# Row maxima of two of a core's four batch elements taken in one pass over 128 rows

## The chip, the cores and the metric

The kernel runs on all 8 cores of one Trainium2 chip. Each core holds 4 of the 32 batch elements (b = 0 to 3) and computes them alone; the cores exchange nothing. The metric is the device time in microseconds (us) of the slowest core.

## The reference

Input x is 32 elements of 375 tokens by 64 features. One layer with three stages is computed:

1. Token choice: a score per token (x times a vector), the best 187 tokens (NSEL) in order of score, each times the sigmoid of its score.
2. Attention on the normed tokens, 8 heads of width 8. Queries and keys are normed to length 1, multiplied by a scale per head, and a bias is added that depends on the head and on the distance of the two tokens alone (a small MLP of that distance). Softmax, values, output projection, residual.
3. A feed-forward stage with 8 experts of which each token weighs the best 2, residual.

```
attn = einsum('bhld,bhmd->bhlm', qn, kn) * scale
attn = softmax(attn + bias[None], axis=-1)
out  = einsum('bhlm,bhmd->bhld', attn, v)
```

## The kernel before

**Tiling.** The 187 tokens of an element stand in two halves of HALF = 94 and 93 (LQ = 188). The 8 heads stand in two groups g of four, and each head has QW = 32 rows of the 128 partitions, in which its float32 queries and keys are kept as high and low float16 parts. The softmax is computed with keys on the partitions, so the maximum of each query's row is needed first, as one more row of the query operand; for this each logit is computed twice.

**Row maxima.** `row_max(b, n)` (L1251) computes, for one half of the queries and two heads (n = 0 to 7, in the order of `ORDER`), 94 rows of 2 x 187 logits into one of two banks of PSUM (`s1`). It uses two matmuls of 374 columns that accumulate: L1266 brings in the bias (`flip16`, a flipped identity of 96 rows, against `bias_q`, in which the bias rows of all heads lie sheared), and L1268 the product of queries (`qT1`, 128 rows, four heads) and keys. So that two heads can be taken in one matmul, `kT` holds each head's keys in a copy of its own in which the other heads' 96 rows are zero. DVE's `split_max` (L851) then reduces the bank to the negative maxima.

**Logits.** `logits(b, u)` (L1281) computes the transposed logits of two heads: two bias matmuls (L1292) and two matmuls of 188 columns on `kT` and `qT2` (L1296), the latter being the queries with the maximum in them, transposed by `queries_less_max` (L1276). ACT's `exps` (L512) make `P` of them, and `weigh` (L1312) multiplies by the values.

**Where kT comes from.** PE's `transpose_heads(b)` (L1246) turns queries and keys of an element into PSUM. ACT copies the queries (`queries_turned`, L492); the keys' four heads are copied by DVE (`transposed_keys`, L844, heads 0 and 1) and by ACT (`keys_turned`, L500, heads 2 and 3), each 32 partitions by 376.

**Order.** Each engine's program is written out by hand, the elements overlapping: while the softmax of element b runs, the row maxima of b+1 are taken. Semaphores hold it together: `row_max(b, n)` waits for `neg_max` of two steps before (the bank is free), and `t1_out`, `t1_act`, `qT1_out` say that keys and queries are there. Ahead of element 1, DVE computes layer-norm moments of elements 2 and 3 (L744, L747), ACT takes the root (`ln_roots(1)`, L432 and L434), DVE refines and applies it (L754 to L758, L794). `high_weights` (L551, L552) prepares expert weights on ACT.

**DMAs.** SP issues nearly all: the input, the bias rows to a scratch in DRAM (L278, L289) and back sheared (`bias_q` L286, `bias_k` L292), expert weights (L293 to L296), outputs (L306). All go through one queue of SP. ACT issues two at the start (L381, L382).

## Time and profile before

| | us |
|---|---|
| median of 2 runs | 104.23 (102.79 to 105.67) |
| profiled execution, its own time | 102.82 |
| its span (slowest core, core 1) | 101.1 |
| spans of the 8 cores | 99.9 to 101.1 |
| mean granted TensorE clock, by core | 0.988 to 1.000 of full speed |
| PE busy | 90.9 |
| DVE busy | 76.8 |
| ACT busy | 58.2 |
| POOL busy | 22.7 |

The span is the time from the first to the last instruction of a core; the 1.7 us between it and the execution's own time lie around it. PE is TensorE, PEld its weight loads, which run beside the matmuls, DVE is VectorE, ACT ScalarE, SP SyncE. A matmul's recorded duration includes its way through the array: back to back they start closer together than they last, so the cost of one is read from the starts. Of the span, 0 to about 28 us are token choice and first projections, 28 to 76 us attention, and the rest the experts.

### The profile page before, as it was taken

The page shows a single profiled execution, that of the slowest core. Times are in us where ns is not written, and L with a number is a line of the kernel's source. Part 1 is how long each engine was busy: PE and PEld are TensorE (multiplying, and loading weights), DVE is VectorE, ACT ScalarE, POOL GpSimd, SP SyncE. Part 2 cuts the span into 40 slices and gives each one's busy share as a digit, 9 for nine tenths or more (in the row PEclk, how much of TensorE's full clock was granted, in tenths as well). Part 3 has the DMA queues.
Part 4 walks back from the last instruction along what each step waited for, and adds up shares of the span by engine and source line. Part 5 has one row for each costly group of instructions (what it writes and reads, how often), then busy time and mean ns, then how long its engine had stood idle before and what let it go on. Part 6 is the DMA issues. An engine that isn't in the chain of part 4 may idle for free.

```text
span 101.1 us, 2534 instructions; the slowest of 8 cores (99.9 to 101.1 us)
## 1 busy us (share of the span) xinstructions
PE 90.9 (90%) x903; PEld 68.7 (68%) x903; DVE 76.8 (76%) x271; ACT 58.2 (58%) x152; POOL 22.7 (22%) x61
## 2 busy tenths in 40 slices
PE   0999999898899699999799999997998999999960
PEld 0685499597886377557585588645846988798840
DVE  5859987989899937784657656878696699998481
ACT  3993443165575856766996656357399656547000
POOL 6570030010040000031040000000000036588880
PEclk9999999999999999999999999999999999999998
DMA  2630070879100000000000000000000000000000
GB/s 45 104 68 0 5 183 4 162 140 325 34 3 0 0 0 6 0 0 3 0 0 6 0 0 0 6 0 0 0 0 6 0 3 9 7 13 19 13 9 19
DMA packets 4514, 3.02 MB, mean 30 GB/s; under 512 B 1251, under 2 KB 4243, under 8 KB 4501
## 3 DMA queue, kind: packets, MB, share of 16 engines
q1 hardware_dynamic: 4351, 2.81, 12.4%
q8 instruction: 7, 0.11, 0.5%
q10 hardware_dynamic: 150, 0.04, 0.3%
q14 instruction: 6, 0.05, 0.2%
HBM read 2.65 MB, written 0.21 MB: 28 GB/s over the span
## 4 chain that ended last, share of the span: by engine, by line
PE 65%; DVE 19%; ACT 7%; issue 4%; POOL 1%; POOLq 0%; ACTq 0%; DVEq 0%
PE s L1292 9%; PE s L1395 7%; PE s L1266 5%; PE s L1384 5%; PE MB L1312 5%; PE s L1296 4%; PE s L1268 4%; PE s L1412 3%; PE s L1361 2%; DVE yo L983 2%; PE s L1227 2%; DVE stack L851 2%; PE s L1187 2%; PE MB L1321 1%; PE MB L1384 1%
## 5 line engine op out<-in xcount | busy, mean ns | idle before, releaser
L851 DVE TENSOR_REDUCE stack<-s 94x2 f16<-94x374 f32 x32 | 16.9, 545 | 8.8 <-PE s L1268 8.5
L512 ACT ACTIVATE P<-s 94x376 f32<-94x376 f32 (+1 forms) x32 | 15.4, 480 | 12.6 <-PE s L1296 10.6
L372 POOL TENSOR_TENSOR yw<-yw 94x256 f32<-94x256 f32 (+2 forms) x21 | 10.6, 503 | 32.7 <-DVE yw L968 31.5
L1292 PE MATMUL s<-bias_k,flip 96*94 96x376 f16 (+1 forms) x64 | 15.7, 325 | 0.1
L1395 PE MATMUL s<-ident 128*128 128x128 f16 (+1 forms) x168 | 13.3, 237 | 2.3 <-POOL ident L318 2.3
L1395 PEld LDWEIGHTS s<-ident 128*128 128x128 f16 (+1 forms) x168 | 11.8, 110 | 3.3 <-POOL ident L318 2.3
L545 ACT ACTIVATE hT<-s,experts_p 128x188 f32<-128x188 f32 x32 | 11.2, 424 | 3.7 <-PE s L1361 3.6
L1266 PE MATMUL s<-bias_q,flip 96*94 96x374 f16 x32 | 10.7, 333 | 1.2 <-ACT kT L500 0.6
L1296 PE MATMUL s<-qT,kT 128*94 128x188 f16 (+1 forms) x64 | 10.4, 243 | 0.0
L1268 PE MATMUL s<-kT,qT 128*94 128x374 f16 x32 | 10.3, 323 | 0.0
L1384 PE MATMUL s<-w,hT 128*94 128x64 f32 x96 | 10.0, 249 | 0.0
L1384 PEld LDWEIGHTS s<-w,hT 128*94 128x94 f32 x96 | 8.8, 162 | 1.4 <-issue 1.1
L1296 PEld LDWEIGHTS s<-qT,kT 128*94 128x94 f16 (+1 forms) x64 | 7.8, 122 | 2.4
L1292 PEld LDWEIGHTS s<-bias_k,flip 96*94 96x94 f16 (+1 forms) x64 | 6.7, 124 | 2.6 <-ACT P L512 0.6
L351 POOL TENSOR_TENSOR stack<-qn,stack 94x128 f16<-94x128 f32 x6 | 2.4, 422 | 26.6 <-ACT stack L479 26.6
L1361 PE MATMUL s<-xsT,w1s 128*128 128x188 f16 x64 | 7.8, 245 | 0.3 <-ACT hT L545 0.3
L1312 PE MATMUL MB<-P,V 93*32 93x188 f32 (+1 forms) x128 | 8.0, 333 | 0.0
L1266 PEld LDWEIGHTS s<-bias_q,flip 96*94 96x94 f16 x32 | 3.9, 121 | 3.7 <-DVE stack L851 1.4
L1361 PEld LDWEIGHTS s<-xsT,w1s 128*128 128x128 f16 x64 | 5.1, 101 | 1.4 <-ACT hT L545 0.7
L730 DVE SCALAR_TENSOR_TENSOR flags<-s,sc,before 125x375 f16<-125x375 f32 x9 | 5.2, 605 | 0.6 <-PE s L1187 0.6
L1312 PEld LDWEIGHTS MB<-P,V 93*32 93x32 f32 (+1 forms) x128 | 2.7, 108 | 2.6 <-issue 1.0
L968 DVE TENSOR_TENSOR yw<-s,wfull 94x512 f32<-94x512 f32 x5 | 3.4, 681 | 1.2 <-PE s L1384 1.2
(188 smaller groups left out, 170.0 us busy)
## 6 DMA issues: line engine op xcount, KB each, us to landing
bias_k<-bias_scratch SPq DMA_DIRECT2D x2, 423.0 KB, 7.7
w1raw<-w_twice_dram SPq DMA_DIRECT2D x1, 512.0 KB
bias_q<-bias_scratch SPq DMA_DIRECT2D x1, 421.5 KB, 4.5
X<-in_x_dram SPq DMA_DIRECT2D x4, 90.0 KB, 3.4
w<-w_rows_dram SPq DMA_DIRECT2D x1, 256.0 KB, 7.2
out_dram<-yo SPq DMA_DIRECT2D x4, 23.5 KB
out_dram<-yo SPq DMA_DIRECT2D x4, 23.2 KB
w_all<-weights_dram SPq DMA_DIRECT2D x1, 65.0 KB
```

Of the source, the lines that this page charges most:

```text
L372: nc.gpsimd.tensor_tensor(yw[:, m, 0:half, :], yw[:, m, 0:half, :], yw[:, m, half:2 * half, :], ALU.add).then_inc(y_sum, 1)
L512: nc.scalar.activation(P[0:rows, pair, 2 * k:2 * k + 2, :].rearrange("p j l -> p (j l)"), s2[0:rows, 512 * k:512 * k + 2 * LQ], ACT.Exp, s ...
L545: nc.scalar.activation(hT[:, e, 2 * b:2 * b + 2, :].rearrange("p t l -> p (t l)"), layer1[n % 4][:, 0:LQ], ACT.Gelu, bias=b1c[:, e:e + 1], ...
L851: nc.vector.tensor_reduce(stack[:, b, half, 0, 2 * j:2 * j + 2, 24:25], s1[0:HALF, 512 * (n % 2):512 * (n % 2) + 2 * NSEL].rearrange("p (h ...
L1266: mm(o.rearrange("p (h m) -> p h m", h=2), flip16[:, :], bias_q[:, 2 * j:2 * j + 2, shear:shear + NSEL], start=True, stop=False)
L1268: mm(o.rearrange("p (h m) -> p h m", h=2), qT1[:, b, g, half * HALF:(half + 1) * HALF], kT[:, b, g, hh:hh + 2, 0:NSEL], start=False, stop= ...
L1292: mm(s2[0:rows, at:at + 2 * LQ].rearrange("p (h l) -> p h l", h=2), flip16[:, 0:rows], bias_k[:, part, h0:h0 + 2, shear:shear + LQ], start ...
L1296: last = mm(s2[0:rows, at + j * LQ:at + (j + 1) * LQ], kT[:, b, g, 2 * k + j, tile * HALF:tile * HALF + rows], qT2[:, g, :], start=False, ...
L1312: last = mm(MB[QW * hh:QW * hh + QW, g * LQ:(g + 1) * LQ], V[0:rows, b, tile, 4 * g + hh, :], P[0:rows, u, hh, :], start=tile == 0, stop=t ...
L1361: last = mm(layer1[n % 4][:, 0:LQ], w1s[:, e, part, :], xsT[:, 2 * b:2 * b + 2, :].rearrange("p t l -> p (t l)"), start=part == 0, stop=pa ...
L1384: last = mm(o[:, (e - at) * C:(e - at + 1) * C], hT[:, e, m, :], w2[:, e, :], start=False, stop=True, skip_group_check=True)
L1395: mm(bank[:, 0:128], operand[:, :], operand[:, :], start=True, stop=True)
```

## The change

For elements 1 and 3 (`MERGED`) a row maximum is taken by one matmul per head instead of two per pair of heads. The stationary operand `row_q` holds in its rows 0 to 95 the flipped identity and in rows 96 to 127 the 32 query rows of one head; the moving operand `row_k` holds in rows 0 to 95 the head's sheared bias and in rows 96 to 127 the head's keys. Two matmuls of 187 columns, each complete in itself, take the place of two of 374.

The fixed rows are filled once: `row_k` by four DMAs of SP from the scratch in DRAM, `row_q` by four from `flip16`; they stand between the expert weights and `w2` in SP's program. Per merged element, DVE copies all turned keys once into `turned_k` (128 partitions by 376); then SP issues four DMAs that place the keys in `row_k` (`rows_placed`) and four that place them in `kT` (`keys_placed`), and ACT issues four that place the queries in `row_q` (`queries_in`), each right behind its copy of the queries.

```diff
@@ SP
+            for half in range(2):
+                for g in range(2):
+                    sp.dma_start(row_k[0:ROWS, :, half, g, 0:NSEL],
+                                 bass.AP(bias_dram.tensor, bias_dram.offset + (2 * H + 4 * g) * RW + 1 + HALF * (1 - half),
+                                         [[1, ROWS], [RW, 4], [1, NSEL]])).then_inc(rows_filled, 16)
+            sp.wait_ge(const_pool, 10)
+            for hh in range(4):
+                sp.dma_start(row_q[0:ROWS, hh, :, :].rearrange("p g (t l) -> p (g t) l", t=2),
+                             flip16[:, :].rearrange("p (o l) -> p o l", o=1).broadcast_to([ROWS, 4, HALF])).then_inc(rows_filled, 16)
             sp.dma_start(w2[:, :, :].rearrange("p e d -> p (e d)"), w2_rows).then_inc(c_moe2, 16)
+            for i, b in enumerate(MERGED):
+                quads = [slice(QW * hh, QW * hh + QW) for hh in range(4)]
+                passed(sp, s1_ready, 16 * i)
+                sp.wait_ge(t1_out, 2 * b + 2)
+                for hh in range(4):
+                    sp.dma_start(row_k[ROWS:128, hh, :, :, :].rearrange("p t g l -> p t (g l)"),
+                                 turned_k[quads[hh], i, :, :].rearrange("p (o g) l -> p o (g l)", o=1)
+                                 .broadcast_to([QW, 2, 2 * LQ])).then_inc(rows_placed, 16)
+                if b == 3:
+                    sp.wait_ge(kT_zero, 2)
+                for hh in range(4):
+                    sp.dma_start(kT[quads[hh], b, :, hh, :], turned_k[quads[hh], i, :, :]).then_inc(keys_placed, 16)
@@ ACT
+            def queries_placed(b):
+                passed(act, s1_ready, 16 * MERGED.index(b))
+                act.wait_ge(qT1_out, b + 1)
+                for hh in range(4):
+                    act.dma_start(row_q[ROWS:128, hh, :, :],
+                                  qT1[QW * hh:QW * hh + QW, b, :, :]).then_inc(queries_in, 16)
@@ ACT
             repeated_parts(1)
+            queries_turned(1)
+            queries_placed(1)
+            ln_roots(1)
+
+            queries_less_max(0, 0)
+            exps(0, 0)
             high_weights()
-            ln_roots(1)
-
-            queries_less_max(0, 0)
-            queries_turned(1)
-            exps(0, 0)
-            keys_turned(1)
             exps(0, 1)
@@ ACT
             queries_turned(3)
+            queries_placed(3)
             exps(2, 0)
-            keys_turned(3)
@@ DVE
+            def turned_keys(b):
+                dve.wait_ge(t1_ready, b + 1)
+                nc.vector.tensor_copy(turned_k[:, MERGED.index(b), :, :], t1_view[1]).then_inc(t1_out, 2)
@@ DVE
             split_max(0, 3)
+            turned_keys(1)
             moments(3)
@@ DVE
             split_max(0, 5)
-            transposed_keys(1, 0)
-            transposed_keys(1, 1)
             split_max(0, 6)
@@ DVE
-            for hh in range(2):
-                transposed_keys(3, hh)
+            turned_keys(3)
@@ PE, row_max
+                if n == 0 and b in MERGED:
+                    pe.wait_ge(rows_filled, 16 * 8)
+                    pe.wait_ge(rows_placed, 16 * 4 * (MERGED.index(b) + 1))
+                    pe.wait_ge(queries_in, 16 * 4 * (MERGED.index(b) + 1))
@@ PE, row_max
+                if b in MERGED:
+                    for i in range(2):
+                        last = mm(o[:, i * NSEL:(i + 1) * NSEL], row_q[:, hh + i, g, half * HALF:(half + 1) * HALF],
+                                  row_k[:, hh + i, half, g, 0:NSEL], start=True, stop=True)
+                    last.then_inc(s1_ready, 1)
+                    return
@@ PE, logits
+                if u == 0 and b in MERGED:
+                    pe.wait_ge(keys_placed, 16 * 4 * (MERGED.index(b) + 1))
```

The waits on `t1_act` count two fewer per merged element.

**ACT ahead of element 1.** Before (`stack` being the last parts of element 1's stack, then the expert weights, the root `ln_y`, the first `qT` being element 0's queries less their maximum, the second element 1's turned queries, `P` an exponential, `kT` the keys of heads 2 and 3):

```order
L486 ACTIVATE stack<-qn 94x2x8x8 x2
L551 ACTIVATE w1s<-w1raw 128x8x128
L552 ACTIVATE wrs<-experts_p 128x8
L432 ACTIVATE ln_y<-mv,eps 94x4
L434 ACTIVATE ln_y<-ln_y 94x4
L505 ACTIVATE qT<-s 128x188
L492 ACTIVATE qT<-s 128x376
L512 ACTIVATE P<-s 94x376
L500 ACTIVATE kT<-MA 32x2x188 x2
L512 ACTIVATE P<-s 94x376
```

and the same place of ACT's program in the changed kernel:

```order
L518 ACTIVATE stack<-qn 94x2x8x8 x2
L524 ACTIVATE qT<-s 128x376
L531 DMA row_q<-qT 32x376 x4
L464 ACTIVATE ln_y<-mv,eps 94x4
L466 ACTIVATE ln_y<-ln_y 94x4
L545 ACTIVATE qT<-s 128x188
L552 ACTIVATE P<-s 94x376
L591 ACTIVATE w1s<-w1raw 128x8x128
L592 ACTIVATE wrs<-experts_p 128x8
L552 ACTIVATE P<-s 94x376
```

The copy of the turned queries and four DMA issues stand ahead of the root now, the expert weights behind the first exponential, and the two key copies are gone.

**DVE at the same place.** Before (`TENSOR_REDUCE` is `split_max`; `stats` and `mv` the moments of element 3):

```order
L851 TENSOR_REDUCE stack<-s 94x2 x3
L744 BN_STATS stats<-hsel 94x6 x2
L747 BN_AGGR mv<-stats 94x2 x2
L785 TENSOR_SCALAR ln_v<-mv 94x4
L851 TENSOR_REDUCE stack<-s 94x2
L754 SCALAR_TENSOR_TENSOR ln_t<-ln_y 94x4
L756 TENSOR_TENSOR ln_t<-ln_t,ln_v 94x4
L758 SCALAR_TENSOR_TENSOR ln_y<-ln_t,ln_y 94x4
L794 TENSOR_SCALAR xn<-hsel,mv,ln_y 94x64 x4
L851 TENSOR_REDUCE stack<-s 94x2
L844 COPY kT<-MA 32x2x188 x2
L851 TENSOR_REDUCE stack<-s 94x2 x4
```

and in the changed kernel:

```order
L896 TENSOR_REDUCE stack<-s 94x2 x3
L889 COPY turned_k<-MA 128x376
L784 BN_STATS stats<-hsel 94x6 x2
L787 BN_AGGR mv<-stats 94x2 x2
L825 TENSOR_SCALAR ln_v<-mv 94x4
L896 TENSOR_REDUCE stack<-s 94x2
L794 SCALAR_TENSOR_TENSOR ln_t<-ln_y 94x4
L796 TENSOR_TENSOR ln_t<-ln_t,ln_v 94x4
L798 SCALAR_TENSOR_TENSOR ln_y<-ln_t,ln_y 94x4
L834 TENSOR_SCALAR xn<-hsel,mv,ln_y 94x64 x4
L896 TENSOR_REDUCE stack<-s 94x2 x5
```

The two copies behind the normalising are gone, and one copy stands ahead of the moments.

## Rows read from the trace of the kernel before

**Rows 1.** The page: span; packets, MB and share of SP's DMA queue.

```profile
span 101.1 us, 2534 instructions; the slowest of 8 cores (99.9 to 101.1 us)
...
q1 hardware_dynamic: 4351, 2.81, 12.4%
```

**Rows 2.** Busy time by stretch (span; busy us and instructions; clock, DMA, GB/s).

```profile
36.59:48.04 11.45, 11.29 (x106) 7.91 (x105) 8.21 (x20) 7.66 (x22) 1.16 (x4) 1.00 0.01 2
58.74:69.70 10.96, 10.96 (x104) 7.67 (x102) 8.11 (x33) 5.95 (x17) 0.00 (x0) 1.00 0.01 1
```

**Rows 3.** Timeline of PE: row maxima of element 3; logits' matmuls (start, us).

```profile
58.74 0.33 PE L1266 MATMUL s<-bias_q,flip 96*94 96x374 f16 x1
58.90 0.32 PE L1268 MATMUL s<-kT,qT 128*94 128x374 f16 x1
59.06 0.32 PE L1266 MATMUL s<-bias_q,flip 96*94 96x374 f16 x1
...
60.14 0.33 PE L1296 MATMUL s<-qT,kT 128*94 128x188 f16 x2
60.31 0.32 PE L1266 MATMUL s<-bias_q,flip 96*94 96x374 f16 x1
```

**Rows 4.** Critical chain, ahead of element 1 (start, us).

```profile
31.05 0.31 ACT ln_y L432
...
33.64 0.24 DVE kT L844
...
33.92 0.35 DVE kT L844
...
35.36 0.26 PE s L1276 x2
```

**Rows 5.** Critical chain, element 1's second projection.

```profile
39.34 0.67 PE s L1227 x4
...
41.38 0.48 DVE stack L851
...
41.91 0.26 PE s L1276 x2
```

**Rows 6.** Timeline of PE and ACT: heads turned; ACT's first DMAs; ACT's copies.

```profile
30.18 0.33 PE L1246 MATMUL MA<-ident,stack 94*128 94x94 f16 x4
...
36.59 0.33 PE L1266 MATMUL s<-bias_q,flip 96*94 96x374 f16 x1
...
0.81 0.53 ACTq L381 DMA_DIRECT2D rel<-rel_log_dram  x1
1.37 0.37 ACTq L382 DMA_DIRECT2D small_p<-small_dram  x1
...
31.71 0.47 ACT L492 ACTIVATE qT<-s 128x376 f16<-128x376 f16 x1
```

**Rows 7.** Timeline of SP: DMA issues (start, us of the issue).

```profile
9.60 0.27 SPq L278 DMA_DIRECT2D bias_scratch<-dist  x1
10.96 0.33 SPq L286 DMA_DIRECT2D bias_q<-bias_scratch  x1
...
17.19 1.37 SPq L294 DMA_DIRECT2D w1raw<-w_twice_dram  x1
```

**Rows 8.** Busy time by stretch, for the DMA share (last but one) and GB/s.

```profile
13.00:14.00 1.00, 1.00 (x22) 1.00 (x19) 0.99 (x3) 0.72 (x3) 0.61 (x1) 1.00 1.04 289
17.00:26.00 9.00, 8.00 (x107) 7.02 (x104) 8.10 (x34) 3.68 (x13) 0.41 (x2) 1.00 0.76 185
26.00:36.00 10.00, 8.63 (x87) 6.65 (x85) 8.80 (x31) 7.18 (x19) 1.16 (x4) 1.00 0.01 2
```

**Rows 9.** Timelines of ACT and DVE ahead of element 3.

```profile
54.92 0.48 ACT L512 ACTIVATE P<-s 94x376 f32<-94x376 f32 x1 [0.70 <-PE MB L1312]
55.43 0.98 ACT L500 ACTIVATE kT<-MA 32x376 f16<-32x376 f16 x2
...
54.55 0.71 DVE L844 COPY kT<-MA 32x376 f16<-32x376 f16 x2
```

More of the change, by code:

```diff
@@ L43 @@
 GATES = 9
+MERGED = (1, 3)
 MAXTILES = 2 * max(count for _, count in CHUNKS)
@@ L74, in normed, with turned @@
     return sum(4 * tiles(k) + 3 + roots(k) for k in range(c))
+def turned(b):
+    return 2 * sum(k not in MERGED for k in range(b + 1))
 def passed(eng, sem, value):
@@ L166, in audio_tower @@
         qT2 = sb("qT2", [128, 2, LQ], f16)
+        turned_k = sb("turned_k", [128, len(MERGED), 2, LQ], f16)
+        row_k = sb("row_k", [128, 4, 2, 2, LQ], f16)
+        row_q = sb("row_q", [128, 4, 2, LQ], f16)
         V = sb("V", [HALF, B, 2, H, QW])
@@ L253, in audio_tower @@
          c_small, c_weights, c_rows, m2b_scaled, t1_act, kT_zero, low0_done, sooner_done, low_done,
-         b2_done, b2_masked, y_sums, spare) = [S[n] for n in names]
+         b2_done, b2_masked, y_sums, rows_filled, rows_placed, keys_placed, queries_in, spare) = [S[n] for n in names]
         gates = (gates0, gates1, gates2)
@@ L1222, in queries_keys_values @@
                     pe.wait_ge(t1_out, 4)
-                    pe.wait_ge(t1_act, 4)
+                    pe.wait_ge(t1_act, turned(1))
                     pe.wait_ge(qT1_out, 2)
@@ L1237, in transpose_heads @@
                 passed(pe, t1_out, 2 * b)
-                passed(pe, t1_act, 2 * b)
+                passed(pe, t1_act, turned(b - 1))
                 pe.wait_ge(xnT_out, 1)
@@ L1260, in row_max @@
                 if n == 1:
[L1261 removed]
+                    pe.wait_ge(t1_act, turned(b))
+                if n == 0 and b in MERGED:
+                    pe.wait_ge(rows_filled, 16 * 8)
+                    pe.wait_ge(rows_placed, 16 * 4 * (MERGED.index(b) + 1))
+                    pe.wait_ge(queries_in, 16 * 4 * (MERGED.index(b) + 1))
                 passed(pe, neg_max, 8 * b + n - 1)
                 o = s1[0:HALF, 512 * (n % 2):512 * (n % 2) + 2 * NSEL]
+                if b in MERGED:
[4 more added lines that the diff above has]
+                    return
                 shear = HALF * (1 - half)
@@ L1549, in _ @@
             pe.wait_ge(t1_out, 2 * B)
-            pe.wait_ge(t1_act, 2 * B)
+            pe.wait_ge(t1_act, turned(B - 1))
             transpose_normed(0)
@@ L1561, in _ @@
             pe.wait_ge(t1_out, 2 * B)
-            pe.wait_ge(t1_act, 2 * B)
+            pe.wait_ge(t1_act, turned(B - 1))
             pe.wait_ge(neg_max, 8 * B)
```

6 lines of the change are left out of this document (3 added, 3 removed).

## The prediction, made before the changed kernel ran

> **What bounds the kernel now.** I read the page, then the busy time by stretch, then the chain of waits in order of time, then the timelines of PE, ACT and DVE around the places the change touches. The span is 101.1 us [rows 1] and the execution's own time 102.82, so 1.7 us lie outside the span. In the stretch in which element 1's row maxima stand, 36.59 to 48.04, PE is busy 11.29 of 11.45 us, and in element 3's, 58.74 to 69.70, 10.96 of 10.96 [rows 2]; DVE has 8.21 and 8.11 there, ACT 7.66 and 5.95. So in both places PE is the bound, and a PE instruction that goes should shorten the path, as long as no chain of DVE and ACT takes over. Ahead of element 1 it is different: from 31.05 to 35.36 the chain that ends last runs over ACT's root, DVE's refinement and normalising, DVE's two key copies and its last two maxima of element 0, and PE waits for the end of that [rows 4]. The change touches all three stretches.
>
> **PE's saving.** A matmul of 374 columns starts 0.16 us after the one before it (58.74, 58.90, 59.06), so a row maximum costs 0.32 us [rows 3]. Two matmuls of 188 columns, each with its own load of 94 weights on 128 rows, take 0.17 us together (60.14 to 60.31) [rows 3]; this is the very shape of the new pair, so a new row maximum costs 0.16 and saves 0.16. There are 8 in each of 2 elements: 16 x 0.16 = 2.56 us of PE's time. A rule of the Trainium skill speaks against it: "TensorE: Matmul & The Clock Gate", section "The mechanism", has a weight load overlap running matmuls only where the two use different row groups of the array, and here both use all 128 rows. By that rule the change saves little or nothing on PE; by the rows it saves half, and I go by the rows.
>
> **What of it stays.** In element 1 there is one place where PE waits for others whatever it saves: PE's second projection (39.34) is followed by ACT's squares, DVE's lengths, the fourth maximum of element 1 (41.38) and PE's transposing of queries at 41.91, which waits for it [rows 5]. Three row maxima lie ahead of the projection and count, the fourth lies beside this chain and its 0.16 is lost; the last four count. So 7 x 0.16 = 1.12 here. In element 3 PE has no idle time at all [rows 2] and DVE, though busy 8.11 of 10.96, follows PE, so 8 x 0.16 = 1.28. Together -2.40. The two matmuls per logit pair, all exponentials and everything after 76 us stay as they are.
>
> **The added DMA issues on ACT.** This is the largest cost. Behind the copy of the turned queries ACT now issues four DMAs, ahead of the root on which the chain of rows 4 hangs. Element 1's heads are turned by 30.51 (30.18 + 0.33), the copy takes 0.47 [rows 6], so ACT begins to issue at about 31.0. What an issue costs ACT the trace shows twice: 0.53 and 0.37 [rows 6], mean 0.45, while SP issues too. SP's cheapest in these rows is 0.27, its dearest 1.37, the latter with much already queued [rows 7]. I take the mean, 4 x 0.45 = 1.8; the ends are 4 x 0.27 = 1.1 and 4 x 1.37 = 5.5. The root then starts at 32.8 instead of 31.05, +1.8. DVE's new copy ahead of the moments (one of 0.36, half of the 0.71 that two take in rows 9) delays the root's input by half a microsecond, but beside the issues, so it costs nothing while they last longer than that. What DVE gives back is the two key copies, from 33.64 to 34.27 [rows 4]: -0.66. The end of the chain comes 1.8 - 0.7 = 1.1 us later. ACT's expert weights move behind the first exponential; they are 1.2 us on an engine of which the two key copies (0.98, as in rows 9) go, and PE waits for the normalising at that time, so I count nothing for them. The Trainium skill has it otherwise: "DMA: Bandwidth & Descriptors", section "Issuing engines are not separate DMA queues", calls the sequencer's time to start a DMA usually small beside the DMA itself. The two rows show 0.37 and 0.53, nearly as long as an exponential.
>
> At element 3 the same four issues stand ahead of an exponential that starts at 54.92 after 0.70 us of waiting for PE, and the key copies behind it, 0.98, are gone [rows 9]. 1.8 is about 0.70 + 0.98, so nothing; with 1.37 each it would be some 3.8 us, of which PE sees most.
>
> **The placed keys.** The first row maximum of element 1 starts at 36.59 [rows 6] and would now start at about 37.7. It needs the eight fills and four of SP's placing DMAs. SP's queue is empty by 26 us (share 0.01 behind it) [rows 8]. The fills are 4 x 96 x 4 runs of 374 bytes and as many of 188, 3072 runs. The queue's 4351 packets took 12.4% of 16 engines' 101.1 us [rows 1], 46 ns each: 3072 x 46 / 16 = 8.8 us. From both sides: by bytes at the 289 GB/s of rows 8 the 0.86 MB take 3.0 us; at twice 46 ns they take 17.7. I take 46 ns, the mean over the queue, so the queue is empty at 34.8, the placing (256 runs, 0.7 us) done at 35.5, and it lands 1.4 us later, the time from issue to the next instruction that waited for it for a small DMA (9.60 to 10.96) [rows 7]: 36.9. That is 0.8 ahead of 37.7: no cost, but a narrow margin. Element 3's keys leave DVE at about 54.9 [rows 9], four issues of 0.3 to 0.5 and a landing of 1.4 end at 57.3 to 58.3, ahead of 58.74. Expert weights behind the fills have until about 70 us. The placing of kT is needed by the logits, some 5 us later, and costs nothing.
>
> **Sum.** 102.82 - 2.40 + 1.1 = 101.5 us, against the profiled execution. The median of the two runs, 104.23, is 1.4 above that execution, the faster of them, 102.79, equal to it; the figure is for an execution like these two. 2% (2.1 us) is about what a measurement of this kernel can tell from no change.
>
> **Rivals.**
>
> A. *The fills are slow and element 1's row maxima wait for SP's placing (slower).* Place: PE's first row maximum of element 1. For it: 3072 runs of under 512 bytes, in a queue whose mean comes from larger ones, and a margin of only 0.8 us. Against: by bytes they are cheap. Each ns per run adds 3072 / 16 ns = 0.19 us. The margin is used up at 50 ns a run, the whole gain at 57. At 70 ns: 24 x 0.19 = 4.6, less 0.8, so 101.5 + 3.8 = 105.3.
>
> B. *ACT's issues are dear.* They come while SP issues its placing DMAs and its queue is still full. Break-even of the whole change is at (2.40 + 0.66) / 4 = 0.77 us each; at 1.0 each it is 102.82 - 2.40 + 4.0 - 0.7 = 103.7.
>
> C. *The issues are cheap*, 0.27 each: 102.82 - 2.40 + 1.1 - 0.7 = 100.8.
>
> D. *The weight loads are not hidden.* Each of the two short matmuls has a load of its own, and if that stands between them the new row maximum takes 0.32 like the old one, and only the cost stays: 102.82 + 1.1 = 103.9. Against it stands the pair of 0.17 us in rows 3. This is what the rule of the Trainium skill's page "TensorE: Matmul & The Clock Gate", section "The mechanism", would do.
>
> **How the numbers follow.** Forecast 0.45, A 0.2, B 0.13, C 0.17, D 0.05. The forecast's own range, issues from 0.35 to 0.6, is 101.1 to 102.2. The range of all is 100.4 (C, with 0.4 for places where the shorter PE work also frees a waiting engine) to 104.6 (B whole, A up to 66 ns). Faster by over 2% (below 100.7) needs C at its best: 0.15. Slower by over 2% (above 104.9) needs A at 68 ns a run or more, or B at 1.3 us an issue: 0.17. The rest, 0.68, is within 2%.
>
> **What would show it.** Right: the new row maxima start 0.16 us apart as pairs; the stretch from element 3's first row maximum to its last weighing is 1.3 us shorter; ACT's issues take some 1.8 us and the root starts near 32.8; PE's queries of element 0's second group come 1.1 us later than 35.36; and row maximum 0 of element 1 waits for no DMA. Wrong: PE idle ahead of that row maximum put down to a DMA on `row_k` (A); issues of 1 us (B); pairs 0.3 us apart (D); or DVE idle behind PE in element 3 turned into PE idle behind DVE, which would mean that DVE's 8.11 us are spread badly and the 1.28 is not given.

## The result and the profile after

The change made the kernel slower: the median is 104.61 us over 11 runs (103.87 to 106.97) against 102.74 over 10 runs of the kernel before (102.54 to 105.67) on the same chip. The ratio is 1.0174, with a 95% interval of [1.0146, 1.0202], or +1.8 us. The forecast was -1.3 us.

In some executions, of the kernel before too, one core falls 3 to 4 us behind the others, and the ratios leave these out. The profiled execution of the changed kernel, 107.19 us, is such a one: core 6 was some 3.8 us behind the others at 28 us, ahead of everything the change touches. So the changed kernel is read on cores 3 and 5, and not on core 6, the slowest. The list of cores:

```profile
core 3: 101.7 us, clock 0.983
...
core 5: 102.6 us, clock 0.960
```

All cores but core 6 took 101.7 to 103.6 us (before: 99.9 to 101.1), and every core's clock is below 0.984 (before: 0.988 and more). That the mean clock fell on all cores is the first thing to follow up.

**The row maxima.** PE's timeline, core 3, ahead of and in element 1 (start, us, then the instruction; in brackets the idle time before it and what ended it). It answers to rows 3, 4 and 6, which are of core 1; on core 3 of the kernel before everything in this part stands 1.07 us earlier.

```profile
33.82 0.86 PE L1347 MATMUL s<-bias_k,flip 96*94 96x376 f16 x2 [2.84 <-ACT qT L545]
...
34.78 0.52 PE L1319 MATMUL s<-bias_q,flip 96*94 96x374 f16 x1
35.10 0.52 PE L1321 MATMUL s<-kT,qT 128*94 128x374 f16 x1
...
37.82 0.26 PE L1329 MATMUL s<-ident,stack 94*128 94x94 f16 x2
...
39.05 0.48 PE L1314 MATMUL s<-row_k,row_q 128*94 128x187 f16 x4
39.37 0.48 PE L1347 MATMUL s<-bias_k,flip 96*94 96x376 f16 x2
```

From bottom to top: four short matmuls (L1314), two row maxima, take 0.32 us from 39.05 to 39.37, so 0.16 each where it was 0.32 [rows 3]. They wait for nothing; their data have long been there. But they start at 39.05 instead of 35.52 (36.59 on core 1 [rows 6]). PE has lost the time before: it stands still for 2.84 us up to 33.82 and waits for ACT's copy of element 0's queries less their maximum (L545); then matmuls of 374 columns follow each other every 0.32 us (34.78, 35.10) and not every 0.16 as before and after. The half speed is a matter of the clock. The busy time by stretch (span; busy us and instructions of PE, PEld, DVE, ACT, POOL; granted clock, DMA share, GB/s), core 3:

```profile
30.00:33.00 3.00, 0.97 (x10) 0.66 (x8) 1.42 (x7) 0.28 (x1) 0.00 (x0) 1.00 0.72 177
33.00:36.00 3.00, 2.18 (x8) 1.55 (x9) 2.27 (x9) 1.69 (x5) 0.00 (x0) 0.61 0.29 66
36.00:39.00 3.00, 2.86 (x19) 2.07 (x18) 0.75 (x2) 1.99 (x6) 0.00 (x0) 0.82 0.03 6
```

The same view, core 5:

```profile
33.00:36.00 3.00, 2.51 (x10) 1.84 (x11) 2.46 (x9) 1.72 (x4) 0.00 (x0) 0.50 0.27 59
36.00:39.00 3.00, 3.00 (x17) 2.27 (x16) 0.55 (x1) 1.79 (x6) 0.00 (x0) 0.50 0.00 0
```

Around the end of PE's idle time the granted clock falls from 1.00, to a mean of 0.61 in the next stretch on core 3 and to 0.50 on core 5, where it stays for 6 us. All eight cores show such a fall; on core 0 it begins some 1.7 us behind the end of the wait and lasts from about 35.4 to 42.3. The lower level, 0.50, is 1.2 GHz, the upper one 2.4. In the kernel before, core 3 has 1.00 in all three of these stretches.

**Why ACT's copy came late.** ACT's timeline, core 3, which answers to rows 6:

```profile
29.80 0.48 ACT L524 ACTIVATE qT<-s 128x376 f16<-128x376 f16 x1 [1.28 <-PE MA L1289]
30.32 2.65 ACTq L531 DMA_DIRECT2D row_q<-qT  x4
33.01 0.30 ACT L464 ACTIVATE ln_y<-mv,eps 94x4 f32<-94x4 f32 x1 [2.73 <-issue]
...
33.46 0.31 ACT L545 ACTIVATE qT<-s 128x188 f16<-128x188 f16 x1
```

The four issues take 2.65 us, 0.66 each, and ACT's engine does nothing meanwhile. Both the root (L464) and, right behind it, the copy on which PE waits (L545) stand behind them. DVE's refinement of the root waits 2.10 us for it.

**Element 3.** PE and ACT, core 3, answering to rows 3 and 9:

```profile
60.17 0.33 PE L1351 MATMUL s<-qT,kT 128*93 128x188 f16 x2
60.60 0.49 PE L1314 MATMUL s<-row_k,row_q 128*94 128x187 f16 x4
```

```profile
55.07 0.47 ACT L524 ACTIVATE qT<-s 128x376 f16<-128x376 f16 x1
55.63 2.42 ACTq L531 DMA_DIRECT2D row_q<-qT  x4
58.15 0.85 ACT L552 ACTIVATE P<-s 94x376 f32<-94x376 f32 x2 [2.60 <-PE s L1321]
```

Two matmuls of 188 columns need 0.16 us, so 60.17 would be followed by 60.33; the row maximum starts at 60.60, 0.27 later. SP's issues that place element 3's keys stand at 56.29 to 58.87 in this run, so with a landing of 2.0 us its last rows come not long before 60.60; experiment 7 tests this. And ACT's issues (2.42) push its exponentials back to 58.15.

**The placed keys.** SP's queue, core 3, which answers to rows 7:

```profile
19.15 4.92 SPq L308 DMA_DIRECT2D row_k<-bias_scratch  x4
24.11 5.39 SPq L313 DMA_DIRECT2D row_q<-flip  x4
...
30.26 2.54 SPq L322 DMA_DIRECT2D row_k<-turned_k  x4
```

The fills are issued at 1.2 to 1.35 us each until 29.5, and the placing can begin at 30.26. The placing itself, core 3 (KB each, median us from issue to landing):

```profile
row_k<-turned_k SPq DMA_DIRECT2D x8, 47.0 KB, 2.0
```

**Where the time went, by landmarks.** Five PE instructions cut the middle of the program: a is the turning of element 1's heads (into MA), b the transposing of queries of element 0's second group, c the turning of element 2's heads, d the sixth transposing of queries of the kind of b (element 2), e the last transposing of element 3's attention output (MB from oT). Intervals in us:

| | a to b | b to c | c to d | d to e | a to e |
|---|---|---|---|---|---|
| before, cores 3 and 5 | 5.18 | 11.20 | 11.59 | 18.22 | 46.19 |
| after, core 3 | 8.39 | 10.07 | 11.86 | 17.24 | 47.56 |
| after, core 5 | 8.48 | 10.83 | 12.42 | 16.97 | 48.70 |

The saving is there: b to c holds element 1's row maxima (-1.13 on core 3; -0.37 on core 5, whose low clock reaches into it) and d to e element 3's (-0.98 and -1.25). More than all of it is lost in a to b, +3.2 and +3.3, the stretch in which ACT issues and the clock falls. From a to e it is +1.4 and +2.5. Over all eight cores a to e is 47.56 to 49.67 (core 0, whose b to c is 12.21), +1.4 to +3.5, where the kernel before has 46.19 or 46.20 on each; the measured +1.8 lies within.

### The profile page after: what moved, and what is told of

Read it like the earlier page. It is cut to its first block, busy times and chain, and to the rows that moved or that the text cites. A ratio compares the mean times of both kernels' runs of the same rounds, so it can differ in the third digit from the quotient of the medians.

```text
span 105.5 us, 2567 instructions; the slowest of 8 cores (101.7 to 105.5 us)
## 1 busy us (share of the span) xinstructions
PE 92.5 (88%) x903; PEld 71.4 (68%) x903; DVE 75.5 (72%) x269; ACT 56.3 (53%) x148; POOL 22.7 (21%) x61
## 4 chain that ended last, share of the span: by engine, by line
PE 63%; DVE 15%; ACT 9%; ACTq 5%; issue 4%; POOL 1%; POOLq 0%; DVEq 0%
PE s L1347 9%; PE s L1450 9%; ACTq L531 5%; PE s L1439 5%; PE s L1351 5%; PE MB L1367 3%; PE s L1314 3%; PE s L1467 3%; PE s L1416 2%; DVE yo L1028 2%; PE s L1270 2%; PE s L1319 2%; PE MA L1247 2%; PE s L1230 2%; PE s L1321 2%
## 5 line engine op out<-in xcount | busy, mean ns | idle before, releaser
L1347 PE MATMUL s<-bias_k,flip 96*94 96x376 f16 (+1 forms) x64 | 16.4, 338 | 3.7 <-ACT qT L545 3.0
L1450 PE MATMUL s<-ident 128*128 128x128 f16 (+1 forms) x168 | 14.8, 253 | 2.3 <-POOL ident L350 2.3
L1450 PEld LDWEIGHTS s<-ident 128*128 128x128 f16 (+1 forms) x168 | 13.2, 119 | 3.3 <-POOL ident L350 2.3
L1351 PE MATMUL s<-qT,kT 128*94 128x188 f16 (+1 forms) x64 | 10.9, 253 | 0.0
L1319 PE MATMUL s<-bias_q,flip 96*94 96x374 f16 x16 | 5.7, 356 | 0.9 <-ACT kT L540 0.6
L1321 PE MATMUL s<-kT,qT 128*94 128x374 f16 x16 | 5.6, 347 | 0.0
L1314 PE MATMUL s<-row_k,row_q 128*94 128x187 f16 x32 | 4.7, 250 | 0.0
L784 DVE BATCH_NORM_STATS2 stats<-hsel 94x6 f32<-94x64 f32 x8 | 1.4, 212 | 4.1 <-ACT hsel L457 4.1
```

The costliest lines, as they stand in the source:

```text
L1314: last = mm(o[:, i * NSEL:(i + 1) * NSEL], row_q[:, hh + i, g, half * HALF:(half + 1) * HALF], row_k[:, hh + i, half, g, 0:NSEL], start=Tr ...
L1319: mm(o.rearrange("p (h m) -> p h m", h=2), flip16[:, :], bias_q[:, 2 * j:2 * j + 2, shear:shear + NSEL], start=True, stop=False)
L1347: mm(s2[0:rows, at:at + 2 * LQ].rearrange("p (h l) -> p h l", h=2), flip16[:, 0:rows], bias_k[:, part, h0:h0 + 2, shear:shear + LQ], start ...
L1351: last = mm(s2[0:rows, at + j * LQ:at + (j + 1) * LQ], kT[:, b, g, 2 * k + j, tile * HALF:tile * HALF + rows], qT2[:, g, :], start=False, ...
L1450: mm(bank[:, 0:128], operand[:, :], operand[:, :], start=True, stop=True)
```

## The experiments

The theory after this reading: PE's saving is what it was forecast to be; ACT's four issues cost twice, because they last 2.65 us in which ACT does nothing else, and because PE's wait behind them brings the clock down. The rivals: a DMA issue on ACT costs its time wherever it stands; the fills and SP's load, not ACT, bring the loss; the PE saving is smaller than it looks. All ratios are against the kernel before on the same chip, and the profile lines and intervals are of core 3 unless said otherwise.

**1. PE's saving without its costs.** Into the kernel before go short pairs whose operands are simply there; this leaves out the maxima of elements 1 and 3 (of their sum with the bias), whose place unrelated numbers take. The first try fills the operands from GpSimd:

```diff
+            nc.gpsimd.memset(row_q[...], 3.0).then_inc(rows_filled, 1)
+            nc.gpsimd.memset(row_k[...], 2.5).then_inc(rows_filled, 1)
...
+                if b in MERGED:
+                    for i in range(2):
+                        last = mm(o[:, i * NSEL:(i + 1) * NSEL], row_q[:, hh + i, g, half * HALF:(half + 1) * HALF],
+                                  row_k[:, hh + i, half, g, 0:NSEL], start=True, stop=True)
```

> The kernel before with the row maxima of elements 1 and 3 taken in the new form, from operands that are constants set once by POOL; no fills and no placing DMAs, copies and orders as before. It leaves out the true maxima of these two elements. It measures what the short pairs give by themselves. By the prediction's step 2.4 us less than before: 100.3. If the loads of weights are not hidden, or DVE takes over as the bound: under 1 us less, 101.7 or more.

Measured: 104.43 us (104.26 to 105.01, 6 runs), where 100.3 was expected. The intervals are as forecast (core 5: b to c 10.08, d to e 16.95, in sum -2.39), but landmark a comes 1.4 us later on core 5 and 2 to 5 us later on cores 0, 2, 3 and 6. GpSimd's fills, at 6.8 to 10.7 us on core 5, are all that was added ahead of a; by what way they delay it is open. As a test of the saving in the total it is inconclusive. The second try reads element 0's turned queries and keys instead and so adds no instruction elsewhere:

```diff
+                if b in MERGED:
+                    for i in range(2):
+                        last = mm(o[:, i * NSEL:(i + 1) * NSEL], qT1[:, 0, g, half * HALF:(half + 1) * HALF],
+                                  kT[:, 0, g, hh + i, 0:NSEL], start=True, stop=True)
```

> The saving alone once more, since setting the constants on POOL had made the early part of that run 1.4 us and on three cores more late. Now the new form reads tiles that are there already: as stationary operand element 0's turned queries, as moving operand element 0's keys, so nothing is added to any engine and only the two matmuls per row maximum of elements 1 and 3 change their size. It leaves out the true maxima of these two elements. By the steps of the prediction that the trace of the first such run bore out (7 x 0.16 and 8 x 0.16 us): 2.4 us less than before, 100.3 us. Rival: the short pairs give less when the rest is undisturbed, 101.5 or more.

Measured: 100.34 us (4 runs) against 102.73, ratio 0.9772 [0.9711, 0.9834], -2.4 us; from a to e it is 43.84 against 46.19, -2.35. The PE side of the forecast, -2.40, holds, and DVE doesn't take over as the bound.

**2. Four issues on ACT, beside queued work.** The kernel before plus four DMAs on ACT, of the same shape, into a spare tile, ahead of the root but right behind work that ACT already has queued, and waiting for nothing new:

```diff
             high_weights()
+            act.wait_ge(qT1_out, 1)
+            for hh in range(4):
+                act.dma_start(spare_q[ROWS:128, hh, :, :],
+                              qT1[QW * hh:QW * hh + QW, 0, :, :]).then_inc(queries_in, 16)
             ln_roots(1)
```

> The kernel before with one thing added: ACT issues four DMAs of the same shape ahead of the root (element 0's queries to a tile that nobody reads). SP is silent at that time. Theory T: the root starts later by what four issues take. If an issue costs 0.66 us even alone, that is 2.7 us and with PE's idle time and clock the kernel is 2 to 4 us slower than before, 105 to 107. If the 0.66 comes from SP issuing at the same time, an issue is 0.3 to 0.4 here and the kernel 0.8 to 1.5 us slower, 103.5 to 104.2. Rival R: no slower than before by more than 0.3.

Measured: 102.77 us (10 runs), ratio 1.0013 [0.9991, 1.0036]: nothing. The expectation, a loss of 0.8 us or more, was wrong, and its rival held. ACT's timeline of this run, core 3:

```profile
27.62 0.58 ACTq L591 DMA_DIRECT2D spare_q<-qT  x1
27.78 0.41 ACT L481 ACTIVATE stack<-qn 94x256 f16<-94x256 f32 x1
...
28.48 1.04 ACT L553 ACTIVATE w1s<-w1raw 128x1024 f16<-128x1024 f32 x1
28.85 0.60 ACTq L591 DMA_DIRECT2D spare_q<-qT  x1
...
29.48 0.60 ACTq L591 DMA_DIRECT2D spare_q<-qT  x1
30.37 0.30 ACT L434 ACTIVATE ln_y<-mv,eps 94x4 f32<-94x4 f32 x1 [0.75 <-DVE mv L753]
```

An issue lasts 0.58 to 0.60 us here too, but the engine works on meanwhile through the ACTIVATEs that were handed to it before. The Trainium skill's page "TensorE: Matmul & The Clock Gate", section "Architectural detail: the array is 16× 32×32, not 1× 128×128", has a queue of eight instructions in front of ScalarE; the trace agrees as far as it shows L481 and L553 running beside the issues. The issues end at 30.08, and the root had to wait for DVE's moments until 30.37 anyway. So an issue's price isn't its duration, but how far it outlasts what is queued ahead of it and what the next instruction has to wait for.

**3. The same issues behind a wait.** Again the kernel before, but the queries' copy moved ahead and the four DMAs waiting for it, as in the change; nothing else of the change is there (no fills, no placing, no short pairs):

```diff
             high_weights()
+            queries_turned(1)
+            act.wait_ge(qT1_out, 2)
+            for hh in range(4):
+                act.dma_start(spare_q[ROWS:128, hh, :, :],
+                              qT1[QW * hh:QW * hh + QW, 1, :, :]).then_inc(queries_in, 16)
             ln_roots(1)
 
             queries_less_max(0, 0)
-            queries_turned(1)
             exps(0, 0)
```

> The kernel before with the four DMAs that cost nothing ahead of the root (0.1% in the run of that kind), now put where the changed kernel has them: ACT's copy of element 1's queries first, then a wait for that copy, then four issues to a tile that nobody reads, then the root; nothing else of the change. Theory T: what matters is that ACT's engine has run dry when the issues begin, since they wait for its last instruction. Issues of 0.6 us each take 2.4 us of ACT, PE idles over 2 us ahead of the first logits, and the time is 2.5 to 4.5 us over the kernel before, 105.2 to 107.2, by the clock's luck. Rival: the issues run beside ACT's queue here too, and cost under 0.5 us.

Measured: 105.59 us (105.38 to 111.44, 4 runs), ratio 1.0279 [1.026, 1.0298], +2.9 us, as expected; a to b is 7.97. In the run of 111.44 cores 0 and 4 have a mean clock of 0.911. ACT, then PE, then the busy time by stretch, core 3:

```profile
30.49 2.45 ACTq L592 DMA_DIRECT2D spare_q<-qT  x4
32.99 0.30 ACT L434 ACTIVATE ln_y<-mv,eps 94x4 f32<-94x4 f32 x1 [2.53 <-issue]
```

```profile
33.79 0.59 PE L1298 MATMUL s<-bias_k,flip 96*94 96x376 f16 x2 [2.64 <-ACT qT L507]
```

```profile
33.00:36.00 3.00, 2.21 (x10) 1.66 (x11) 2.30 (x10) 1.93 (x6) 0.00 (x0) 0.69 0.06 17
```

That is most of the loss of the change in a to b (+2.79 of +3.21), brought about in the kernel before by the place of four issues: the wait lets ACT's engine run dry, the issues then last 2.45 us, PE waits 2.64, the clock falls. Fills and placing aren't needed for it, and SP issues nothing at that time: an issue takes 0.61 here and 0.62 to 0.70 on the cores of the change, so little of its length comes from SP. The copy that was moved ahead isn't the cause: it ends at 30.46, and DVE's moments, for which the root waits in any case, at 30.45.

**4. The clock's part.** The changed kernel, with 36 idle matmuls instead of 6 in the place where PE waits:

```diff
-            keep_awake(6, bank=MB)
+            keep_awake(36, bank=MB)
             logits(0, 0)
```

> The changed kernel with 30 more idle matmuls on PE ahead of the first logits of element 0 (1.6 us of them), into a bank that is free; ACT's issues stay. It tells the clock's part from the wait's. Theory T: PE's idle time there falls from 2.8 to about 1.2 us, the granted clock stays at 2.4 GHz, and the chain behind ends 1.0 to 1.8 us earlier: 102.7 to 103.5 us. If the clock's fall costs nothing, because that stretch waits for ACT and DVE anyway: within 0.5 of the changed kernel.

Measured: 103.38 us (10 runs), ratio 1.0064 [1.0034, 1.0093]. As expected, 102.7 to 103.5. PE and the stretch, core 3:

```profile
30.14 2.17 PE L1450 MATMUL MB<-ident 128*128 128x128 f16 x36
33.33 0.52 PE L1347 MATMUL s<-bias_k,flip 96*94 96x376 f16 x2 [1.01 <-ACT qT L545]
...
35.17 0.36 PE L1319 MATMUL s<-bias_q,flip 96*94 96x374 f16 x1 [0.35 <-DVE stack L896]
...
36.33 0.26 PE L1329 MATMUL s<-ident,stack 94*128 94x94 f16 x2 [0.16 <-DVE stack L896]
```

```profile
33.00:36.00 3.00, 2.32 (x16) 1.71 (x16) 2.64 (x10) 2.17 (x6) 0.00 (x0) 1.00 0.38 92
```

ACT's issues last 2.51 us here and PE's real work resumes just as they let it, but the clock stays at 1.00, and a to b is 7.24: +2.06 for the wait. The difference to the change, 1.0174 - 1.0064 = 0.011 or 1.1 us (by the two intervals, 0.7 to 1.5), is what the clock cost; on core 3 it is 8.39 - 7.24 = 1.15, of which 0.14 is that ACT's issues lasted longer there (2.65 against 2.51). And even with the clock held the change is 0.7 us slower than the kernel before. Behind the wait PE has to wait for DVE's maxima twice more (35.17, 36.33): these stand behind ACT's root and DVE's normalising, so b is reached over DVE here. In the change PE works at half clock from 33.82 until about 37 and reaches b at 37.82 without a wait; there its own slow matmuls are what lasts longest.

**5. Who issues.** First SP, which places the keys anyway, issues the queries' DMAs ahead of them, and ACT none:

```diff
                 passed(sp, s1_ready, 16 * i)
+                sp.wait_ge(qT1_out, b + 1)
+                for hh in range(4):
+                    sp.dma_start(row_q[ROWS:128, hh, :, :],
+                                 qT1[QW * hh:QW * hh + QW, b, :, :]).then_inc(queries_in, 16)
                 sp.wait_ge(t1_out, 2 * b + 2)
...
-            queries_placed(1)
...
-            queries_placed(3)
```

> The changed kernel, with the four DMAs that place the queries issued by SP, ahead of its four that place the keys, and none by ACT. Theory T (the loss is ACT's issues, 0.66 us each, which hold back element 0's queries and the layer-norm root, and the half clock that follows PE's idle time): ACT's root starts near 31 again, PE never waits 2.8 us ahead of the first logits, the clock stays at 2.4 GHz there, and the time is 2 to 4 us under the changed kernel, 100.5 to 102.5 us, the upper end if element 1's row maxima now wait for DMAs, since SP has eight issues ahead of them. Rival R (the added DMA traffic or the waits on PE cost the time, whoever issues): within 0.5 us of the changed kernel, 104 to 105.

Measured: 111.66 us (111.44 to 112.29, 4 runs), some 9 us above the kernel before at 102.70. The expectation, 100.5 to 102.5, was far off, though its first half came true (a to b is 5.23, and PE waits 0.68 ahead of the first logits). Eight issues one behind the other make the keys late. SP and PE, core 3:

```profile
30.49 2.44 SPq L322 DMA_DIRECT2D row_q<-qT  x4
32.97 2.54 SPq L326 DMA_DIRECT2D row_k<-turned_k  x4
```

```profile
37.27 0.63 PE L1308 MATMUL s<-row_k,row_q 128*94 128x187 f16 x4 [1.03 <-DMA row_k<-turned_k]
...
65.63 0.83 PE L1308 MATMUL s<-row_k,row_q 128*94 128x187 f16 x4 [2.69 <-DMA row_k<-turned_k]
```

The waits are 1.03 and 2.69 us, 3.7 in sum, and can't make 9. The cores of this one execution show what adds to them. PE of core 2:

```profile
37.42 0.49 PE L1308 MATMUL s<-row_k,row_q 128*94 128x187 f16 x4 [1.47 <-DMA row_k<-turned_k]
61.28 0.83 PE L1308 MATMUL s<-row_k,row_q 128*94 128x187 f16 x4 [2.67 <-DMA row_k<-turned_k]
```

Busy time by stretch, core 3 and then core 2:

```profile
40.00:50.00 10.00, 10.00 (x72) 6.38 (x71) 5.39 (x13) 5.34 (x15) 0.89 (x3) 0.61 0.01 2
```

```profile
40.00:50.00 10.00, 9.06 (x96) 6.06 (x95) 7.39 (x19) 8.01 (x23) 1.16 (x4) 1.00 0.00 1
```

Core 2 waited longer at element 1, 1.47 us, yet kept its clock at 1.00, and reached element 3's row maximum at 61.28; core 3, at 0.61, reached it at 65.63, though it had started 0.15 us earlier at element 1. So behind a wait of 1.03 us the clock cost some 4.5 us more. Six of the eight cores fell so at element 1 (their clock from 40 to 50 is 0.57 to 0.63), cores 2 and 7 didn't. On core 3 the clock is at 0.50 from 38 to 47 us. Behind element 3's wait it fell on all eight. What decides it isn't shown; it isn't the length of the wait alone. For comparison, idle matmuls ahead of these two waits of the same kernel:

```diff
                 if n == 0 and b in MERGED:
+                    pe.wait_ge(neg_max, 8 * b - 1)
+                    keep_awake((24, 56)[MERGED.index(b)], bank=s1[:, 0:512])
                     pe.wait_ge(rows_filled, 16 * 8)
```

> The run in which SP issued all (111.7 us), with 24 idle matmuls ahead of element 1's first row maximum and 56 ahead of element 3's, where PE waited for the placed rows. The waits are the same, only PE does not stand still in them. If the 9 us of that run over the kernel before are mostly the clock's: the granted clock stays at 1.00, the waits of about 1 and 3 us remain, and the time is 102.7 - 2.4 - 0.7 + 1.0 + 3.0 = 103.6 us, 102.6 to 104.6. If they are the DMA waits themselves: above 109.

Measured: 104.75, 105.25, 107.95 and 110.91 us in four runs; ratio 1.0235 [1.0186, 1.0284], just above the expected 102.6 to 104.6. In the profiled execution, 104.75, all cores stay at 0.99 to 1.00, a to e is 48.33 on core 3 against 55.23 without the idle matmuls, and the execution is 6.7 us shorter than that of the kernel without them, 111.44. Two of the four runs stayed long: in that of 110.91 cores 3, 5 and 7 have a mean clock of 0.951 or 0.952, so the idle matmuls didn't keep it up everywhere; in that of 107.95 core 6 is longer at a clock of 1.00. Why is open.

Second, GpSimd issues them, behind its own work for the element; the key placing stays with SP:

```diff
             for b in range(1, B):
                 low_parts(b)
                 values(b)
+                if b in MERGED:
+                    passed(pool, s1_ready, 16 * MERGED.index(b))
+                    pool.wait_ge(qT1_out, b + 1)
+                    for hh in range(4):
+                        pool.dma_start(row_q[ROWS:128, hh, :, :],
+                                       qT1[QW * hh:QW * hh + QW, b, :, :]).then_inc(queries_in, 16)
...
-            queries_placed(1)
...
-            queries_placed(3)
```

> The changed kernel with the queries' four DMAs issued by POOL, which has nothing else to do at that time in either element; SP and ACT as in the run before it in which SP issued all, so ACT issues none and SP's first DMA places keys. Theory T (the loss is the time in which ACT issues, with the clock that falls behind it): PE does not wait ahead of the first logits, and if POOL's four land by the time of element 1's first row maximum, the full gain is there: 99.8 to 101.0 us. If they land late by 1 us, PE waits there and the clock may fall behind it as it did when SP issued all: 103 to 111. Rival R (the changed form costs something elsewhere): 102 or more without any PE wait over 1 us.

Measured: 100.85 us (4 runs), ratio 0.9829 [0.9785, 0.9873], as expected. GpSimd and PE, core 3:

```profile
30.84 2.15 POOL L403 DMA_DIRECT2D row_q<-qT  x4 [1.22 <-ACT qT L530]
```

```profile
36.16 0.48 PE L1310 MATMUL s<-row_k,row_q 128*94 128x187 f16 x4
...
57.62 0.55 PE L1310 MATMUL s<-row_k,row_q 128*94 128x187 f16 x4 [0.28 <-issue]
```

The issues take 0.54 each, on an engine that has nothing to do. The row maximum of element 1 starts at 36.16 and waits for nothing: all fills and placings, of SP and of GpSimd, are there in time. Only element 3 still loses a half microsecond (a to e: 44.36 against 43.84 with the saving alone).

Third, ACT keeps element 1's issues but takes them behind the first exponential and `high_weights`:

```diff
-            queries_placed(1)
             ln_roots(1)
...
             exps(0, 0)
             high_weights()
+            queries_placed(1)
             exps(0, 1)
```

> The changed kernel with ACT's four issues for element 1 moved behind the first exponential and the expert weights, so that 1.7 us of ACT's work are queued ahead of them; element 3 as changed. Theory T: no wait of PE ahead of the first logits, root at about 31.6; but the queries land near 37 for a row maximum that could start at 35.8, so PE waits about 1 us there. With the clock held: 101 to 102; with the clock falling behind that wait: 103 to 108. Rival R: like the changed kernel, 104 to 105.

Measured: 101.68 us (5 runs), ratio 0.9908 [0.9879, 0.9937], as expected with the clock held. ACT and PE, core 3:

```profile
32.28 1.04 ACT L591 ACTIVATE w1s<-w1raw 128x1024 f16<-128x1024 f32 x1
32.53 1.23 ACTq L531 DMA_DIRECT2D row_q<-qT  x2
```

```profile
35.93 0.49 PE L1314 MATMUL s<-row_k,row_q 128*94 128x187 f16 x4 [0.27 <-DMA row_q<-qT]
```

The issues now run beside the expert weights (L591) and a to b is 5.24 again; the queries land 0.27 us late, where 1 us was expected. Moving one line turned +1.8 us into -0.9. Against GpSimd's version b to c is 0.5 longer, of which 0.27 is this wait (the rest is open), and c to d 0.5 longer, where element 3's issues still stand on ACT.

**6. What sets an issue's 0.6 us.** The kernel before, with six issues of unlike shape in the place of experiment 2: 32x376 (line 594), 128x376 (595), 16x376 (596) within SBUF; 32x376 (597) and 96x376 (598) to DRAM; 32x64 (599) within SBUF.

```diff
             high_weights()
+            act.wait_ge(qT1_out, 1)
+            q0 = qT1[:, 0, :, :].rearrange("p g l -> p (g l)")
+            w0 = spare_q[:, :, :, :].rearrange("p h g l -> p h (g l)")
+            act.dma_start(w0[ROWS:128, 0, :], q0[0:QW, :]).then_inc(queries_in, 16)
+            act.dma_start(w0[:, 1, :], q0).then_inc(queries_in, 16)
+            act.dma_start(w0[0:16, 2, :], q0[0:16, :]).then_inc(queries_in, 16)
+            act.dma_start(spare_dram[0:QW, :], q0[0:QW, :]).then_inc(queries_in, 16)
+            act.dma_start(spare_dram[QW:128, :], q0[QW:128, :]).then_inc(queries_in, 16)
+            act.dma_start(w0[0:QW, 3, 0:C], q0[0:QW, 0:C]).then_inc(queries_in, 16)
```

> The kernel before with six DMAs that nobody reads, issued by ACT ahead of the root, to see what an issue costs by its shape: SBUF to SBUF 32 x 376, 128 x 376, 16 x 376; SBUF to DRAM 32 x 376 and 96 x 376; SBUF to SBUF 32 x 64. If an issue costs by its runs, 128 x 376 is the longest and 16 x 376 the shortest. If it costs by its kind, the two to DRAM take 0.25 like the outputs and the others 0.6. The time itself is about that of the kernel before, up to 1 us more.

Measured in a single run, 103.67 us. ACT's queue and the root behind it, core 3:

```profile
28.58 0.59 ACTq L595 DMA_DIRECT2D spare_q<-qT  x1
...
29.20 0.60 ACTq L596 DMA_DIRECT2D spare_q<-qT  x1
...
30.46 0.44 ACTq L598 DMA_DIRECT2D spare_dram<-qT  x1
...
31.50 0.30 ACT L436 ACTIVATE ln_y<-mv,eps 94x4 f32<-94x4 f32 x1 [1.53 <-DVE mv L760]
```

128 partitions take 0.59 us and 16 take 0.60: the number of rows doesn't set it, nor does the place they go to (0.59 and 0.44 for DRAM), and 64 columns in place of 376 take 0.52. Neither form of the expectation is borne out, and what sets the time stays open; this kernel's own output DMAs, 94x64 to DRAM from SP, take only 0.24 to 0.28 each. It would follow that one issue for all four heads would be the cheaper way, where a form of it exists; that was not tried.

The run shows the price of an issue once more. The six end at 31.45, DVE's moments at 30.67 (the line puts the root's wait down to them, but they had long been there). The root is 0.79 late as counted from landmark a, and a to b is 5.97, 0.79 above the kernel before: what outlasts the work ahead is paid, and no more.

**7. A better version.** GpSimd issues, and DVE turns element 3's keys ahead of two of element 2's maxima, so that SP's placing starts earlier:

```diff
+            turned_keys(3)
             split_max(2, 4)
             split_max(2, 5)
-            turned_keys(3)
```

> The run in which POOL issues the queries' DMAs (100.85 us), with DVE's copy of element 3's turned keys moved ahead of two maxima of element 2, where DVE waits 1.4 us for PE anyway, so that SP places the keys about 1 us sooner. Theory: element 3's first row maximum then waits for no DMA (it lost 0.3 to 0.5 us there), 100.3 to 100.6 us. Rival: the copy itself or the DMAs are not what that stretch waits for: 100.85 as before it.

Measured: a ratio of 0.9791 [0.9771, 0.9811] to the kernel before, -2.1 us, as expected (6 runs, 100.48 to 103.44, median 101.96). PE, core 3:

```profile
57.15 0.48 PE L1310 MATMUL s<-row_k,row_q 128*94 128x187 f16 x4
```

The row maximum of element 3 has no wait ahead of it, and a to e is 43.86, as with the saving alone. This version beats both kernels, and nearly all of the 2.4 us is there. On the whole (intervals of core 3):

| kernel | ratio to before | a to b | b to c | c to d | d to e |
|---|---|---|---|---|---|
| before | 1 | 5.18 | 11.20 | 11.59 | 18.22 |
| after | 1.0174 | 8.39 | 10.07 | 11.86 | 17.24 |
| before, issues beside queued work | 1.0013 | 5.18 | 11.21 | 11.59 | 18.22 |
| before, issues behind the wait | 1.0279 | 7.97 | 11.15 | 11.59 | 18.22 |
| after, PE kept busy | 1.0064 | 7.24 | 10.08 | 11.83 | 17.24 |
| after, issues behind the exponential | 0.9908 | 5.24 | 10.59 | 12.11 | 16.96 |
| after, SP issues all | (111.66 us) | 5.23 | 15.77 | 11.59 | 22.64 |
| after, GpSimd issues | 0.9829 | 5.24 | 10.08 | 11.59 | 17.45 |
| the same, keys turned early | 0.9791 | 5.23 | 10.08 | 11.59 | 16.96 |
| saving alone | 0.9772 | 5.18 | 10.09 | 11.59 | 16.98 |

## Why the prediction was wrong

**The step that failed is "The added DMA issues on ACT".** It had 1.1 us; the stretch lost 3.2. Three things in it were off.

- *The size of an issue.* It took the mean of two issues at the program's start, 0.45 [rows 6]. The four took 2.65 us, 0.66 each. By the step's own formula that is 2.65 - 0.7 = 1.95, and with the clock held experiment 4 measured +2.06. There, counted from landmark a, the root came 2.56 us later and b 2.06, so DVE gave back 0.50 of the 0.66. So for ACT's part the formula was right and the term too small by 0.9. The range named for the step held the value. (The 0.66 is no gain by itself: without ACT's issues a to b is 5.24 and not 4.5, since DVE's new copy then holds the root back by 0.55.)
- *Who waits.* The step followed the root and DVE's normalising. With the clock held that is indeed the path to b. But behind the same issues stood also ACT's copy of element 0's queries (L545), and for it PE stood still, 2.84 us. The step didn't have this idle time, and it is what the next point hangs on.
- *The clock.* No step priced what PE's wait does to its clock, though the granted clock stands in the view that was read, at 1.00 through this part. Behind the wait it fell to 1.2 GHz on cores 3 and 5; this cost 1.1 us in the time (1.0174 against 1.0064). With the true size of the issues alone the forecast would have been 102.82 - 2.40 + 1.95 = 102.4, still a gain where there was a loss. Element 3 (below, 0.5 on core 3) and the clock bring it to 104.0; the rest is not assigned, though some cores kept the low clock longer than core 3 (core 0: 49.67 from a to e).

The mean clock fell on every core, to 0.960 to 0.983, so this was no accident of core 3.

**At element 3** the step said nothing lost. Lost were 0.27 us on core 3 and 0.83 on core 5 between c and d, where ACT's issues hold up the exponentials: they took 2.42 us on core 3 and 2.97 on core 5, and PE then waited 0.20 and 0.76 for an exponential. On core 3 another 0.27 was lost ahead of the first row maximum. With the issues on GpSimd the first vanishes (11.59), with the keys turned early the second too (16.96). By the issues' size the loss could have been foreseen: 2.42 against the 0.70 + 0.98 that was reckoned as cover [rows 9].

**PE's saving was right**, in the single instruction (0.16), in the stretch (-1.12 and -1.27) and in the total (-2.4), all in experiment 1. What stays of it was also right: of element 1's eight maxima seven count. The rule from the Trainium skill, "TensorE: Matmul & The Clock Gate", section "The mechanism", by which a weight load overlaps only with matmuls on other row groups, isn't borne out: L1314 loads 94 weights on all 128 rows for each of the two matmuls of a pair, and a pair starts 0.16 us behind the last.

**The placed keys** of element 1 came in time, as forecast, though not as worked out. The fills were issued by 29.5, the landing took 2.0 us and not 1.4, and with ACT out of the way the row maximum ran at 36.16 without a wait. In the change itself PE came so late (39.05) that the margin was never tested. Element 3's came late, against the forecast: four issues took 2.5 us and not 1.2 to 2.0, the landing 2.0 and not 1.4, and what PE lost ahead of its first row maximum went with keys turned earlier (experiment 7). Rival A, PE waiting for SP's placing, didn't happen at element 1 in the change; it did in experiment 5 with SP issuing all, where 1.03 us of waiting were enough to lose several.

**The weighing of the sequencer's time.** The Trainium skill calls it usually small beside the DMA ("DMA: Bandwidth & Descriptors", section "Issuing engines are not separate DMA queues"). Here an issue of 0.66 us stands beside a landing of 2.0; four of them are longer than the transfer. Yet in experiment 2 they cost nothing. The prediction was right to go by the rows, and wrong to take the price for one that depends on the issue alone.

**The rivals.** B, dear issues, named the right engine: its price for 0.66 each is 102.82 - 2.40 + 2.64 - 0.7 = 102.4, and its break-even of 0.77 each wasn't reached. So B as it was priced leaves the change faster than before; with the clock held the change measured 1.0064, somewhat slower, since element 3 lost too, and the clock added its part. C and D fell: the issues weren't cheap, and the loads were hidden. The range ended at 104.6 and the result is 104.61; that it came so near is luck, since that end was made of A and B, and about half of the distance from the forecast came from the clock and from element 3.

## What to carry to other kernels

In these runs a DMA issue cost its engine what it outlasted the work already queued ahead of it and the waits that stood there anyway. Put it behind long instructions or on an idle engine, and not behind a wait for that engine's own last result; the same four issues here cost 0 or 2.9 us by their place. When a change makes PE wait for as long as here, 1 to 3 us, price the clock with it: the slow matmuls behind such a wait cost 1.1 us in the change and some 4.5 in experiment 5. Where PE was busy for a whole stretch, a saving on its instructions showed one to one in the total (-2.35 of 2.40).

## What the hardware showed that was not expected

- The placing issues on ACT and SP took some 0.6 to 0.78 us each, and in experiment 6 it made no difference whether 16 or 128 partitions moved (0.60, 0.59); on GpSimd four took 2.15. The fills, of 384 small runs each and one behind the other, took 1.2 to 1.35 each on SP. The outputs took 0.24 to 0.28.
- ACT's issues run beside ACTIVATEs that were queued before them, 0.58 us each with no loss.
- PE waits of 1.02 to 1.06 us were followed by half clock for some 10 us on six of eight cores, while waits of 1.04 and 1.47 on the other two in the same execution weren't; and in experiment 4 1.01 us of waiting behind 36 idle matmuls wasn't followed by a drop either.
